# A decoder layer on eight cores: key weights between the query halves, and VectorE rotating keys before queries

## The chip, the cores and the metric

The kernel runs on the 8 cores of one Trainium2 chip. Each core works on one element of the batch and exchanges nothing with the others; they share the chip's memory. The metric is the device time of one execution in microseconds, that of the slowest core. The time of the kernel before is the median of 3 runs.

## The reference

Three sub-layers, each followed by a residual addition and a LayerNorm, on x of shape (8, 128, 512) in float32. The change touches the first alone:

```
q = (x @ Wq) -> 32 heads of 16;  k = (x @ Wk), v = (x @ Wv) -> 8 heads of 16
q, k = rope(q), rope(k)          # [x1*c - x2*s, x1*s + x2*c] on the halves of each head
k_h, v_h = repeat(k, 4), repeat(v, 4)
attn = softmax(causal(q k_h^T / 4));  x = layernorm(x + (attn v_h) @ Wo)
x = layernorm(x + cross_attention(x, [context, x]))    # 32 heads of 128, 4 key heads
x = layernorm(x + base(x) + 2 * lora_experts(x))       # top 2 of 8 experts
```

## The kernel before, in words

Each engine has its program written out by hand in `decoder`: `block.sync` (SP, the DMA issues), `block.gpsimd` (POOL), `block.tensor` (PE), `block.scalar` (ACT), `block.vector` (DVE). The order of the calls in each is the order of the work, and semaphores tie them.

SP's queue. It issues xt (x transposed), then the query weights in quarters (`query_weights(a, half)`: `a` is the half of the heads, `half` the half of the four contraction chunks; L285, semaphore `wq_in[2a+half]`) and the key weights (`wkv` L290, `wk_in`). Two transfers after the first four go out only behind landings: a wait for `wq_in[0]`, then a quarter, a wait for `wq_in[1]`, then the last quarter, a wait for `wk_in`, then the value weights (L297), the context (L298) and the stream of 1 MB blocks of cross-attention weights (`raw`, L307 to L315), whose first block comes in halves.

Self-attention. TensorE projects queries (`project_q(a, chunks)`, L415) into `QB[a]`, keys (`project_k`, L423) into `KEYB` and values (`project_v`, L432). Each of its four contraction chunks of queries is a matmul of 128x256, of keys or values 128x128. VectorE applies the rotary embedding (`rotate`, L975 to L977): `r1 = v * cos`, written beside the source in PSUM, and `r2` in two instructions, one for each half of every head. `rope_q` adds them into `qrot` (L992), `rope_k(half)` into `kpad` (L984) twice, since the keys stand in two copies with zeros in place of every other head, so that a block of 32 rows matches a quadrant. TensorE transposes queries and keys (`transpose_q`, `transpose_k`, L384), ScalarE copies them out of PSUM to `qt` (scaled) and `kt` (L764). `masked` writes the causal mask into the scores' banks (L460); its fourth wave needs the bank of the query transposes, so it waits for `qt_copied`. `scores` (L471) needs `qt_copied` and `kt_copied`. VectorE then takes the negated maxima (L1018), ScalarE the exponentials (L798), TensorE transposes the probabilities (L384), sums and weighs the values (L493) and projects out (L520).

Cross-attention and after. Every weight block is split into a high part (`wh`, L356 on GpSimd for the first eight pieces, L764 on ScalarE for the others) and a low part (`wl`, L358, all 72 on GpSimd), and TensorE multiplies in three passes (L393). A block's slot is loaded again once GpSimd has split it. Then follow the LayerNorm, the experts and the output.

The order on TensorE around the change is this part of its program:

```
            project_q(0, range(C))
            project_k()
            transpose_q(0)
            project_q(1, (0,))
            masked((NS // 2 - 1,))
            transpose_k(0)
            project_q(1, (1,))
            scores(0, range(NS // 2))
            transpose_k(1)
            project_q(1, (2, 3))
            project_v()
```

Of the kernel before, what the change touches and what calls it, by code (L numbers as in the profile page):

```python
# [17 lines left out]
F32 = mybir.dt.float32  # L18
# [3 lines left out]
ALU = mybir.AluOpType  # L22
# [4 lines left out]
P = 128  # L27
B, T, D = 8, 128, 512
C = D // P
# [51 lines left out]
def decoder(nc, x, xt_in, context, sa_wq, sa_wkv, sa_wo, stream, lora, base_b, table, out):  # L81
    with ExitStack() as ctx:
        def sbuf(name, shape, dt=F32, scope=ctx):
            return scope.enter_context(nc.sbuf_tensor(name, shape, dt))
# [39 lines left out]
        xt = sbuf("xt", [P, C, T], F32, sa)  # L124
        rot2 = sbuf("rot2", [P, 4, H // 2, HD], F32, sa)
        qrot = sbuf("qrot", [P, 2, D // 2], F32, sa)
        kpad = sbuf("kpad", [P, 2, 2, NS // 2, 2, HD], F32, sa)
        qt = sbuf("qt", [P, C, T], F32, sa)
        kt = sbuf("kt", [P, 2, 2 * T], F32, sa)
        vpad = sbuf("vpad", [P, KV, 3 * HD], F32, sa)  # L130
# [77 lines left out]
        block = ctx.enter_context(nc.Block())  # L208


        QB, KEYB, VALB, QTB, KTB = bank[0:2], bank[6], bank[0], (bank[5], bank[1]), (bank[0], bank[6])
        SC, WO_ACC = bank[2:6], bank[7]
        KB, VB, KXB, X1B = (bank[4], bank[0]), bank[1], bank[2], (bank[3], bank[5])
        XS, XPT, XO, XQT, XQ, XY = bank[0:2], bank[2:4], bank[4], bank[5], bank[6], bank[7]
# [67 lines left out]
        def _(sp):  # L282
            def query_weights(a, half):
                chunks = slice(half * C // 2, (half + 1) * C // 2)
                sp.dma_start(wq[:, a, chunks, :], sa_wq[a, :, chunks, :]).then_inc(wq_in[2 * a + half], 16)  # L285

            sp.dma_start(xt[:], xt_in).then_inc(xt_landed, 16)
            query_weights(0, 0)
            query_weights(0, 1)
            sp.dma_start(wkv[:, :, 0:KD], sa_wkv[:, :, 0:KD]).then_inc(wk_in, 16)  # L290

            sp.wait_ge(wq_in[0], 16)
            query_weights(1, 0)
            sp.wait_ge(wq_in[1], 16)
            query_weights(1, 1)
            sp.wait_ge(wk_in, 16)
            sp.dma_start(wkv[:, :, KD:2 * KD], sa_wkv[:, :, KD:2 * KD]).then_inc(wv_in, 16)  # L297
            sp.dma_start(cx_raw[:], context).then_inc(cx_in, 16)  # L298
            for n in range(NW):
# [81 lines left out]
        def _(pe):  # L381
            def transpose_blocks(dst, srcs):
                for j, s in enumerate(srcs):
                    last = pe.transpose(dst[:, j * P:(j + 1) * P], s, ident[:])  # L384
                return last
# [41 lines left out]
            def project_v():  # L427

                pe.wait_ge(wv_in, 16)
                pe.wait_ge(kt_copied, 1)  # L430
                for c in range(C):
                    mm = pe.matmul(VALB[:, 0:KD], xt[:, c, :], wkv[:, c, KD:2 * KD], start=(c == 0), stop=(c == C - 1),  # L432
                                   skip_group_check=True)
                mm.then_inc(v_ready, 1)
# [6 lines left out]

            def transpose_k(half):
                pe.wait_ge(roped_k, half + 1)
                transpose_blocks(KTB[half], [kpad[:, half, e].rearrange("p r e d -> p (r e d)") for e in range(2)])\
                    .then_inc(kt_ready, 1)

            def transpose_q(half):

                pe.wait_ge(roped_q, half + 1)
                transpose_blocks(QTB[half], [qrot[:, half, j * P:(j + 1) * P] for j in range(2)]).then_inc(qt_ready, 1)  # L450

            def masked(waves):
# [202 lines left out]
            pe.wait_ge(made, 5)  # L655
            masked(range(NS // 2 - 1))
            add_x(range(C))
            project_q(0, range(C))
            project_k()
            transpose_q(0)  # L660
            project_q(1, (0,))
            masked((NS // 2 - 1,))
            transpose_k(0)
            project_q(1, (1,))
            scores(0, range(NS // 2))
            transpose_k(1)
            project_q(1, (2, 3))
            project_v()
            transpose_probs(0)
            transpose_q(1)  # L670
# [89 lines left out]
        def _(act):  # L760
# [118 lines left out]
            act.dma_start(consts[:], table).then_inc(consts_in, 16)  # L879
            act.wait_ge(made, 13)  # L880
            bring_table(ACT.Exp)
            queries_scaled(0)
            keys_in_blocks()
            exponentials(0)
            exponentials(1)
            probs_copy(0)
# [69 lines left out]
        def _(dve):  # L956
# [11 lines left out]
            def rotate(src, heads, part, beside):  # L968

                v, r1 = (t.rearrange("p (h d) -> p h d", h=heads) for t in (src, beside))  # L970
                r2 = rot2[:, part, 0:heads, :]
                cos = consts[:, C_COS:C_COS + HD].unsqueeze(1).to_broadcast([P, heads, HD])
                nsin = consts[:, C_NSIN:C_NSIN + HALF].unsqueeze(1).to_broadcast([P, heads, HALF])
                sin = consts[:, C_SIN:C_SIN + HALF].unsqueeze(1).to_broadcast([P, heads, HALF])
                dve.tensor_tensor(r1, v, cos, ALU.mult)  # L975
                dve.tensor_tensor(r2[:, :, 0:HALF], v[:, :, HALF:], nsin, ALU.mult)
                link(dve.tensor_tensor(r2[:, :, HALF:], v[:, :, 0:HALF], sin, ALU.mult))  # L977
                return r1, r2

            def rope_k(half):  # L980

                r1, r2 = rotate(KEYB[:, half * KD // 2:(half + 1) * KD // 2], KV // 2, 2 + half, KEYB[:, 2 * KD + half * KD // 2:2 * KD + (half + 1) * KD // 2])
                for e in range(2):
                    last = dve.tensor_tensor(kpad[:, half, e, :, e, :], r1, r2, ALU.add)  # L984
                last.then_inc(roped_k, 1)

            def rope_q(half):

# [138 lines left out]

            dve.wait_ge(made, 6)
            dve.wait_ge(consts_in, 16)
            rope_q(0)  # L1130
            dve.wait_ge(k_ready, 1)
            rope_k(0)
            rope_k(1)
            negated_maximum(0)
            negated_maximum(1)
            rope_q(1)
# [125 lines left out]
```

## Time and profile before

| what | value |
|---|---|
| median of 3 runs | 137.92 us (137.69 to 138.04) |
| profiled execution, its own time | 138.56 us |
| its span, slowest core (core 7) | 136.8 us (cores: 135.1 to 136.8) |
| busy on core 7: PE, DVE, ACT, POOL | 129.3, 86.2, 93.6, 106.0 us |
| granted TensorE clock, mean over the cores' spans | 0.986 to 0.996 |
| chain that ended last, by engine (core 7) | POOL 57%, PE 23%, DMA 12%, DVE 3% |
| query weights, a quarter: 256 KB | 4.4 us from issue to landing (median) |
| key or value weights: 256 KB | 6.0 us |
| 1 MB blocks of the stream | 4.9 us |

The span is from the first to the last instruction of a core. Engines: PE is TensorE's matmul and PEld its weight load, DVE VectorE, ACT ScalarE, POOL GpSimd, SPq the queue of SyncE that issues transfers. The chain of waits is followed back from the last instruction, at each step to what released it; the timeline lists instructions in order of time. Two fp32 matmul instructions make one matmul of the program, so four chunks read x8. Times in these views are microseconds from the core's first instruction.

### The profile page before, as it was taken

The numbers are of one execution on the slowest core, as the hardware profiler recorded it, in microseconds if no ns is written. First come the engines' busy times: TensorE is split into PE (matmuls) and PEld (weight loads), VectorE is DVE, ScalarE is ACT, GpSimd is POOL, SyncE is SP. The second block draws the span as 40 slices with busy tenths as digits, with TensorE's granted clock in tenths as the row PEclk, the third lists the DMA queues.
The fourth block names the chain that finished last, engine by engine and source line by source line (L and its number), as shares of the span: only waits on it lengthen the run. The fifth ranks groups of instructions, "written<-read, shape, count | busy, mean of one in ns | idle before, by whom it ended". The sixth has DMA issues, their size and how long they took to land.

```text
span 136.8 us, 2501 instructions; the slowest of 8 cores (135.1 to 136.8 us)
## 1 busy us (share of the span) xinstructions
PE 129.3 (95%) x846; PEld 104.3 (76%) x846; DVE 86.2 (63%) x209; ACT 93.6 (68%) x228; POOL 106.0 (78%) x109
## 2 busy tenths in 40 slices
PE   7999999999999999999999999999899999999940
PEld 1766767758888888899889988997799888865820
DVE  0054988558313468786686686895878978437752
ACT  4003997837997999996986986969975444325251
POOL 7000349999999999999999999999999999960000
PEclk9999999999999999999999999999999999999998
DMA  3877999997557566647646755844845400000002
GB/s 104 197 172 179 199 363 249 391 307 297 153 192 288 175 175 268 199 129 285 216 134 268 252 122 242 280 144 194 307 125 205 145 0 0 0 5 0 0 0 77
DMA packets 5682, 24.06 MB, mean 176 GB/s; under 512 B 675, under 2 KB 1955, under 8 KB 3366
## 3 DMA queue, kind: packets, MB, share of 16 engines
q1 hardware_dynamic: 5382, 23.75, 53.4%
q10 hardware_dynamic: 288, 0.15, 0.4%
q8 instruction: 7, 0.11, 0.4%
q14 instruction: 5, 0.04, 0.1%
HBM read 23.64 MB, written 0.26 MB: 175 GB/s over the span
## 4 chain that ended last, share of the span: by engine, by line
POOL 57%; PE 23%; DMA 12%; DVE 3%; SPq 2%; issue 1%; ACT 1%
POOL wl L358 53%; PE bank L393 16%; DMA raw<-in_stream 7%; DMA wkv<-in_wkv 4%; POOL wh L356 3%; PE bank L745 3%; PE bank L384 2%; DVE stats L1035 1%; PE bank L738 1%; PE bank L751 1%; PE bank L723 1%; SPq L285 1%; SPq L298 0%; ACT y L950 0%; SPq L297 0%
## 5 line engine op out<-in xcount | busy, mean ns | idle before, releaser
L358 POOL TENSOR_TENSOR wl<-raw,wh 128x512 fp32r<-128x512 f32 x72 | 90.3, 1284 | 0.6
L764 ACT ACTIVATE wh<-raw 128x512 fp32r<-128x512 f32 x64 | 35.5, 630 | 4.1 <-DMA raw<-in_stream 3.3
L764 ACT ACTIVATE xpth<-bank 128x512 fp32r<-128x512 f32 x16 | 9.6, 598 | 12.9 <-PE bank L384 12.9
L393 PE MATMUL bank<-wh,xtl 128*128 128x512 f32 x40 | 17.1, 427 | 0.4 <-POOL wl L358 0.4
L393 PE MATMUL bank<-wl,xth 128*128 128x512 f32 x40 | 15.7, 394 | 0.0
L393 PE MATMUL bank<-wh,xth 128*128 128x512 f32 x40 | 15.7, 394 | 0.0
L1110 DVE TENSOR_SCALAR xp<-bank,xsum 128x256 f32<-128x256 f32 x32 | 14.0, 480 | 0.6
L966 DVE TENSOR_TENSOR xptl<-bank,xpth 128x512 fp32r<-128x512 f32 x16 | 11.0, 687 | 5.3 <-ACT xpth L764 5.2
L852 ACT ACTIVATE bank<-bank,xmax 128x256 f32<-128x256 f32 x32 | 14.3, 448 | 0.0
L1101 DVE TENSOR_REDUCE xmax<-bank 128x2 f32<-128x512 f32 x16 | 11.0, 686 | 3.5 <-PE bank L393 3.4
L393 PE MATMUL bank<-wl,xoh 128*128 128x512 f32 x32 | 13.1, 410 | 0.0
L393 PE MATMUL bank<-wh,xoh 128*128 128x512 f32 x32 | 12.5, 391 | 0.0
L1122 DVE CAST xoh<-bank 128x256 fp32r<-128x256 f32 x16 | 6.8, 423 | 6.9 <-PE bank L393 6.9
L393 PE MATMUL bank<-wh,xol 128*128 128x512 f32 x32 | 10.6, 391 | 0.0
L347 POOL CAST cxh<-cx_raw 128x512 fp32r<-128x512 f32 x1 | 0.6, 609 | 12.6 <-DMA cx_raw<-in_context 12.6
L384 PE MATMUL bank<-ident,xp 128*128 128x128 f32 x64 | 9.6, 273 | 0.0
L393 PE MATMUL bank<-kh,xql 128*128 128x256 f32 x32 | 9.5, 298 | 0.0
L393 PE MATMUL bank<-kh,xqh 128*128 128x256 f32 x32 | 9.0, 283 | 0.0
L393 PE MATMUL bank<-kl,xqh 128*128 128x256 f32 x32 | 9.0, 282 | 0.0
L798 ACT ACTIVATE probs<-bank,smax 128x128 f32<-128x128 f32 x32 | 8.9, 377 | 0.1
L393 PEld LDWEIGHTS bank<-wh,xth 128*128 128x128 f32 x40 | 7.5, 188 | 1.8
L393 PEld LDWEIGHTS bank<-wh,xtl 128*128 128x128 f32 x40 | 7.5, 189 | 1.7 <-POOL wl L358 0.7
(154 smaller groups left out, 286.3 us busy)
## 6 DMA issues: line engine op xcount, KB each, us to landing
raw<-in_stream SPq DMA_DIRECT2D x17, 1024.0 KB, 4.9
raw<-in_stream SPq DMA_DIRECT2D x4, 512.0 KB, 12.5
wq<-in_wq SPq DMA_DIRECT2D x4, 256.0 KB, 4.4
wo<-in_wo SPq DMA_DIRECT2D x1, 1024.0 KB, 13.2
raw<-in_lora SPq DMA_DIRECT2D x1, 528.0 KB, 3.4
wkv<-in_wkv SPq DMA_DIRECT2D x2, 256.0 KB, 6.0
xt<-in_xt SPq DMA_DIRECT2D x1, 256.0 KB, 3.5
cx_raw<-in_context SPq DMA_DIRECT2D x1, 256.0 KB, 7.0
```

The lines of the kernel that those rows point to most:

```text
L356: pool.tensor_copy(piece(wh, n, j), piece(raw, n, j)).then_inc(w_hi_pool, 1)
L358: pool.tensor_tensor(piece(wl, n, j), piece(raw, n, j), piece(wh, n, j).bitcast(F32), ALU.subtract).then_inc(w_split, 1)
L384: last = pe.transpose(dst[:, j * P:(j + 1) * P], s, ident[:])
L393: mm = pe.matmul(o, l, r, start=(first and i == 0), stop=(last and i == len(ops) - 1), skip_group_check=True)
L745: pe.matmul(FFB[a][:, 0:D // 2], x2t[:, c, :], base_rows(c)[:, HALVES[a]], start=(c == 0), stop=False, skip_group_check=True)
L764: return act.activation(o, i, ACT.Copy, scale=scale)
L798: last = act.activation(probs[:, g % 2, i, :], SC[g % len(SC)][:, i * T:(i + 1) * T], ACT.Exp, bias=smax[:, g % len(SC), i:i + 1])
L852: last = act.activation(s, s, ACT.Exp, bias=xmax[:, u % 2, j:j + 1], accum_out=xsum[:, u % 2, 0, j:j + 1])
L966: return dve.tensor_tensor(o, whole, high.bitcast(F32), ALU.subtract)
L1101: dve.tensor_reduce(xmax[:, u % 2, :], XS[u % 2][:, :].rearrange("p (j k) -> p j k", j=2), AX_X, ALU.max, negate=True).then_inc(xmax_set, 1)
L1110: last = dve.tensor_scalar(xp[:, u % 2, j, :], XS[u % 2][:, j * KEYS:(j + 1) * KEYS], xsum[:, u % 2, 1, j:j + 1], None, ALU.mult)
L1122: dve.tensor_copy(xoh[:, u % OUT_SLOTS], XO[:, 0:2 * T]).then_inc(xo_hi, 1)
```

## The change

SP issues the key weights between the two quarters of the first query weights; the waits behind them change places in the same way, and a wait for the key weights now stands in front of the last quarter. TensorE projects two chunks of queries, the keys, the other two chunks, then transposes both key halves, and only then the queries; the first scores follow the mask directly, and three chunks of the second queries follow the scores instead of two. ScalarE copies both key halves before the queries. VectorE rotates both key halves before the first queries. `rotate` writes `r2` in one instruction, through a view whose halves are swapped (the table has sin and -sin side by side), and `rope_k` writes both copies of the keys in one addition, since `kpad` now has the copies one head apart (KV + 1 heads long, every other one written). The bank of the first key transposes is bank 5, which the query transposes use too, so these wait for the first key copy; in return the value projection no longer waits for one.

```diff
@@ -124,7 +124,7 @@
         xt = sbuf("xt", [P, C, T], F32, sa)
         rot2 = sbuf("rot2", [P, 4, H // 2, HD], F32, sa)
         qrot = sbuf("qrot", [P, 2, D // 2], F32, sa)
-        kpad = sbuf("kpad", [P, 2, 2, NS // 2, 2, HD], F32, sa)
+        kpad = sbuf("kpad", [P, 2, 2, KV + 1, HD], F32, sa)
         qt = sbuf("qt", [P, C, T], F32, sa)
         kt = sbuf("kt", [P, 2, 2 * T], F32, sa)
         vpad = sbuf("vpad", [P, KV, 3 * HD], F32, sa)
@@ -208,7 +208,7 @@
         block = ctx.enter_context(nc.Block())
 
 
-        QB, KEYB, VALB, QTB, KTB = bank[0:2], bank[6], bank[0], (bank[5], bank[1]), (bank[0], bank[6])
+        QB, KEYB, VALB, QTB, KTB = bank[0:2], bank[6], bank[0], (bank[5], bank[1]), (bank[5], bank[6])
         SC, WO_ACC = bank[2:6], bank[7]
         KB, VB, KXB, X1B = (bank[4], bank[0]), bank[1], bank[2], (bank[3], bank[5])
         XS, XPT, XO, XQT, XQ, XY = bank[0:2], bank[2:4], bank[4], bank[5], bank[6], bank[7]
@@ -286,14 +286,14 @@
 
             sp.dma_start(xt[:], xt_in).then_inc(xt_landed, 16)
             query_weights(0, 0)
+            sp.dma_start(wkv[:, :, 0:KD], sa_wkv[:, :, 0:KD]).then_inc(wk_in, 16)
             query_weights(0, 1)
-            sp.dma_start(wkv[:, :, 0:KD], sa_wkv[:, :, 0:KD]).then_inc(wk_in, 16)
 
             sp.wait_ge(wq_in[0], 16)
             query_weights(1, 0)
+            sp.wait_ge(wk_in, 16)
+            query_weights(1, 1)
             sp.wait_ge(wq_in[1], 16)
-            query_weights(1, 1)
-            sp.wait_ge(wk_in, 16)
             sp.dma_start(wkv[:, :, KD:2 * KD], sa_wkv[:, :, KD:2 * KD]).then_inc(wv_in, 16)
             sp.dma_start(cx_raw[:], context).then_inc(cx_in, 16)
             for n in range(NW):
@@ -427,7 +427,6 @@
             def project_v():
 
                 pe.wait_ge(wv_in, 16)
-                pe.wait_ge(kt_copied, 1)
                 for c in range(C):
                     mm = pe.matmul(VALB[:, 0:KD], xt[:, c, :], wkv[:, c, KD:2 * KD], start=(c == 0), stop=(c == C - 1),
                                    skip_group_check=True)
@@ -441,12 +440,14 @@
 
             def transpose_k(half):
                 pe.wait_ge(roped_k, half + 1)
-                transpose_blocks(KTB[half], [kpad[:, half, e].rearrange("p r e d -> p (r e d)") for e in range(2)])\
+                transpose_blocks(KTB[half], [kpad[:, half].rearrange("p e r d -> p (e r d)")[:, e * P:(e + 1) * P] for e in range(2)])\
                     .then_inc(kt_ready, 1)
 
             def transpose_q(half):
 
                 pe.wait_ge(roped_q, half + 1)
+                if half == 0:
+                    pe.wait_ge(kt_copied, 1)
                 transpose_blocks(QTB[half], [qrot[:, half, j * P:(j + 1) * P] for j in range(2)]).then_inc(qt_ready, 1)
 
             def masked(waves):
@@ -655,16 +656,16 @@
             pe.wait_ge(made, 5)
             masked(range(NS // 2 - 1))
             add_x(range(C))
-            project_q(0, range(C))
+            project_q(0, (0, 1))
             project_k()
+            project_q(0, (2, 3))
+            transpose_k(0)
+            transpose_k(1)
             transpose_q(0)
             project_q(1, (0,))
             masked((NS // 2 - 1,))
-            transpose_k(0)
-            project_q(1, (1,))
             scores(0, range(NS // 2))
-            transpose_k(1)
-            project_q(1, (2, 3))
+            project_q(1, (1, 2, 3))
             project_v()
             transpose_probs(0)
             transpose_q(1)
@@ -879,8 +880,8 @@
             act.dma_start(consts[:], table).then_inc(consts_in, 16)
             act.wait_ge(made, 13)
             bring_table(ACT.Exp)
+            keys_in_blocks()
             queries_scaled(0)
-            keys_in_blocks()
             exponentials(0)
             exponentials(1)
             probs_copy(0)
@@ -969,20 +970,17 @@
 
                 v, r1 = (t.rearrange("p (h d) -> p h d", h=heads) for t in (src, beside))
                 r2 = rot2[:, part, 0:heads, :]
-                cos = consts[:, C_COS:C_COS + HD].unsqueeze(1).to_broadcast([P, heads, HD])
-                nsin = consts[:, C_NSIN:C_NSIN + HALF].unsqueeze(1).to_broadcast([P, heads, HALF])
-                sin = consts[:, C_SIN:C_SIN + HALF].unsqueeze(1).to_broadcast([P, heads, HALF])
+                cos, sines = (consts[:, o:o + HD].unsqueeze(1).to_broadcast([P, heads, HD]) for o in (C_COS, C_SIN))
+                v4, s4, r4 = (t.rearrange("p h (u d) -> p h u d", u=2) for t in (v, sines, r2))
                 dve.tensor_tensor(r1, v, cos, ALU.mult)
-                dve.tensor_tensor(r2[:, :, 0:HALF], v[:, :, HALF:], nsin, ALU.mult)
-                link(dve.tensor_tensor(r2[:, :, HALF:], v[:, :, 0:HALF], sin, ALU.mult))
+                link(dve.tensor_tensor(r4[:, :, ::-1, :], v4, s4, ALU.mult))
                 return r1, r2
 
             def rope_k(half):
 
                 r1, r2 = rotate(KEYB[:, half * KD // 2:(half + 1) * KD // 2], KV // 2, 2 + half, KEYB[:, 2 * KD + half * KD // 2:2 * KD + (half + 1) * KD // 2])
-                for e in range(2):
-                    last = dve.tensor_tensor(kpad[:, half, e, :, e, :], r1, r2, ALU.add)
-                last.then_inc(roped_k, 1)
+                r1, r2 = (r.unsqueeze(1).to_broadcast([P, 2, NS // 2, HD]) for r in (r1, r2))
+                dve.tensor_tensor(kpad[:, half, :, 0:KV:2, :], r1, r2, ALU.add).then_inc(roped_k, 1)
 
             def rope_q(half):
 
@@ -1127,10 +1125,10 @@
 
             dve.wait_ge(made, 6)
             dve.wait_ge(consts_in, 16)
-            rope_q(0)
             dve.wait_ge(k_ready, 1)
             rope_k(0)
             rope_k(1)
+            rope_q(0)
             negated_maximum(0)
             negated_maximum(1)
             rope_q(1)
```

TensorE's queue from the first query projection to the values, before; `qrot` are rotated queries, `kpad` rotated keys, `kt` and `qt` their transposed copies:

```order
L415 MATMUL bank<-wq,xt 128x256 [waits wq_in1]
L415 MATMUL bank<-wq,xt 128x256
L423 MATMUL bank<-wkv,xt 128x128 [waits wk_in]
L423 MATMUL bank<-wkv,xt 128x128 x3
L384 MATMUL bank<-ident,qrot 128x128 [waits roped_q]
L384 MATMUL bank<-ident,qrot 128x128
L415 MATMUL bank<-wq,xt 128x256 [waits wq_in2]
L460 MATMUL bank<-maskb,identb 128x512 [waits qt_copied]
L384 MATMUL bank<-ident,kpad 128x128 [waits roped_k]
L384 MATMUL bank<-ident,kpad 128x128
L415 MATMUL bank<-wq,xt 128x256
L471 MATMUL bank<-kt,qt 128x256 [waits qt_copied,kt_copied]
```

The same place with the change:

```order
L423 MATMUL bank<-wkv,xt 128x128 [waits wk_in]
L423 MATMUL bank<-wkv,xt 128x128 x3
L415 MATMUL bank<-wq,xt 128x256 [waits wq_in1]
L415 MATMUL bank<-wq,xt 128x256
L384 MATMUL bank<-ident,kpad 128x128 [waits roped_k]
L384 MATMUL bank<-ident,kpad 128x128
L384 MATMUL bank<-ident,kpad 128x128 [waits roped_k]
L384 MATMUL bank<-ident,kpad 128x128
L384 MATMUL bank<-ident,qrot 128x128 [waits kt_copied,roped_q]
L384 MATMUL bank<-ident,qrot 128x128
L415 MATMUL bank<-wq,xt 128x256 [waits wq_in2]
L461 MATMUL bank<-maskb,identb 128x512 [waits qt_copied]
```

The key transposes, one pair ahead of the scores and one behind them before, now both stand ahead of the query transposes, and the mask is the last thing in front of the scores.

VectorE's queue from its start to the first maxima, before (L975 is the product with cos, L976 and L977 the two with sin, L984 and L992 the additions):

```order
L975 TENSOR_TENSOR bank<-bank,consts 128x256 [waits q_ready,consts_in,made]
L976 TENSOR_TENSOR rot<-bank,consts 128x16x8
L977 TENSOR_TENSOR rot<-bank,consts 128x16x8
L992 TENSOR_TENSOR qrot<-bank,rot 128x4x2x32 [waits dve_chain]
L975 TENSOR_TENSOR bank<-bank,consts 128x64 [waits k_ready]
L976 TENSOR_TENSOR rot<-bank,consts 128x4x8
L977 TENSOR_TENSOR rot<-bank,consts 128x4x8
L984 TENSOR_TENSOR kpad<-bank,rot 128x4x16 [waits dve_chain]
L984 TENSOR_TENSOR kpad<-bank,rot 128x4x16
```

With the change:

```order
L975 TENSOR_TENSOR bank<-bank,consts 128x64 [waits k_ready,consts_in,made]
L976 TENSOR_TENSOR rot<-bank,consts 128x4x2x8
L983 TENSOR_TENSOR kpad<-bank,rot 128x2x4x16 [waits dve_chain]
L975 TENSOR_TENSOR bank<-bank,consts 128x64
L976 TENSOR_TENSOR rot<-bank,consts 128x4x2x8
L983 TENSOR_TENSOR kpad<-bank,rot 128x2x4x16 [waits dve_chain]
L975 TENSOR_TENSOR bank<-bank,consts 128x256 [waits q_ready]
L976 TENSOR_TENSOR rot<-bank,consts 128x16x2x8
L990 TENSOR_TENSOR qrot<-bank,rot 128x4x2x32 [waits dve_chain]
```

Six instructions of keys now stand ahead of the queries' three, where the queries' four stood ahead of the keys' ten.

## Rows read from the trace of the kernel before

**Rows 1.** Chain of waits, core 7: start us, us, what.
```profile
9.41 10.03 DMA raw<-in_stream
...
33.55 63.85 POOL wl L358 x51
```

**Rows 2.** Timeline, core 7: start us, us, engine, line, operation, [idle before <-releaser].
```profile
97.44 0.19 PEld L393 LDWEIGHTS bank<-wh,xtl 128*128 128x128 f32 x1 [0.67 <-POOL wl L358]
```

**Rows 3.** Spans and mean granted clock of the cores.
```profile
core 0: 135.9 us, clock 0.989
...
core 7: 136.8 us, clock 0.996
```

**Rows 4.** First cross-attention matmul, timelines of core 0 and core 7.
```profile
30.32 0.80 PE L393 MATMUL bank<-wh,cxl 128*128 128x512 f32 x1
...
30.05 0.80 PE L393 MATMUL bank<-wh,cxl 128*128 128x512 f32 x1
```

**Rows 5.** Chain of waits, core 6, from 0 to 32 us.
```profile
5.97 1.74 PE bank L415 x8
...
10.09 0.39 PE bank L460
...
11.17 1.15 PE bank L471 x16
12.31 0.37 PE bank L384 x2
12.69 0.86 PE bank L415 x4
13.55 0.89 PE bank L432 x8
...
15.95 0.43 PE bank L460 x2
```

**Rows 6.** Timeline, core 6, VectorE.
```profile
7.84 0.43 DVE L975 TENSOR_TENSOR bank<-bank,consts 128x256 f32<-128x256 f32 x1 [7.84 <-PE bank L415]
8.18 0.28 DVE L976 TENSOR_TENSOR rot<-bank,consts 128x128 f32<-128x128 f32 x1
...
8.70 0.42 DVE L992 TENSOR_TENSOR qrot<-bank,rot 128x256 f32<-128x256 f32 x1
9.04 0.22 DVE L975 TENSOR_TENSOR bank<-bank,consts 128x64 f32<-128x64 f32 x1
9.17 0.18 DVE L976 TENSOR_TENSOR rot<-bank,consts 128x32 f32<-128x32 f32 x1
...
9.48 0.35 DVE L984 TENSOR_TENSOR kpad<-bank,rot 128x64 f32<-128x64 f32 x2
9.75 0.22 DVE L975 TENSOR_TENSOR bank<-bank,consts 128x64 f32<-128x64 f32 x1
...
13.59 0.43 DVE L975 TENSOR_TENSOR bank<-bank,consts 128x256 f32<-128x256 f32 x1
```

**Rows 7.** Timeline, core 6, ScalarE.
```profile
9.65 0.38 ACT L764 ACTIVATE qt<-bank 128x256 f32<-128x256 f32 x1 [6.12 <-PE bank L384]
```

**Rows 8.** Timeline, core 6, TensorE's weight loads.
```profile
14.92 0.20 PEld L384 LDWEIGHTS bank<-ident,qrot 128*128 128x128 f32 x2 [0.25 <-DVE qrot L992]
...
15.29 0.20 PEld L384 LDWEIGHTS bank<-ident,probs 128*128 128x128 f32 x2 [0.17 <-ACT probs L798]
```

**Rows 9.** SP's queue after its first wait, core 6, then core 0.
```profile
4.79 0.81 SPq L285 DMA_DIRECT2D wq<-in_wq  x2
7.41 0.55 SPq L297 DMA_DIRECT2D wkv<-in_wkv  x1
...
4.91 1.57 SPq L285 DMA_DIRECT2D wq<-in_wq  x2
8.09 0.55 SPq L297 DMA_DIRECT2D wkv<-in_wkv  x1
```

**Rows 10.** Chain of waits, core 0.
```profile
6.60 1.83 PE bank L415 x8
```

## The prediction

> **What bounds the kernel now.** I read the chain of waits first, since the busy shares (PE 95%) do not say which wait ends last. On the profiled core, core 7, the first cross-attention key rows land at 19.4 us, GpSimd starts on them, and from 33.55 us 51 subtractions follow in a row [rows 1] until TensorE, whose weight load has then waited 0.67 us, gets the one it needs at 97.44 us [rows 2]. From there TensorE and the closing LayerNorm carry the span. So core 7 is bound by the landing of a transfer and by GpSimd's pace, not by self-attention.
>
> The cores are not alike. Core 7 ends at 136.8 us, core 0 at 135.9 [rows 3]. On core 0 no wait for GpSimd is in the chain: the first cross-attention matmul starts at 30.32 us [rows 4], and the core ends 105.6 us later. Core 7 starts it at 30.05, which by the same distance gives 135.65; I put the other 1.15 us down to waits like the one at 97.44, which shows 0.67 of it. Two kinds of core compete for the maximum: those that TensorE carries from the start, where every delay of self-attention reaches the end, and those that GpSimd carries, where a delay of self-attention under about 1 us costs nothing.
>
> The time of the profiled execution is 138.56 us, 1.76 more than its slowest span. The median shown is 137.92, which by the same 1.76 is a slowest span of 136.16: between core 0's and core 7's. In an ordinary run the slowest core is therefore mostly one of the first kind, or only just of the second.
>
> The stretch that the change rewrites I read on core 6, which no transfer holds up. Query projection 5.97, mask matmul 10.09, scores 11.17 [rows 5]; between the first two VectorE rotates the queries, 7.84 to 9.12 [rows 6], and ScalarE copies them, scaled, at 9.65 [rows 7]. Scores start 3.33 us after VectorE does. The keys' rotation starts at 9.04 and takes 0.71 us per half [rows 6], beside this chain.
>
> **The change part by part, for core 6.** Start of VectorE: before it waited for four query chunks, 1.74 us of TensorE [rows 5]. Now for two query chunks (0.87) and four key chunks (0.89, the price of the four value chunks of the same shape [rows 5]): 1.76. So VectorE starts at the same 7.84, as long as the key weights have landed by 5.97 + 0.87 = 6.84.
>
> Rotation of a key half: before, five instructions, 0.71 us from start to start (9.04 to 9.75) [rows 6]. Now the cosine product 0.13 to the next start, one 64-element product 0.22 long like the present 64-element one, 0.03 for the link, and one 128-element addition with 0.20 to the next start, which is what the 128-element product at 8.18 takes (0.52 to the addition at 8.70, less 0.28 + 0.04 for its twin). That is 0.58, for two halves 1.16. These now lie in front of the queries.
>
> Rotation of the queries: 0.34, one 256-element product at 0.43 (the present 256-element one) instead of 0.20 and 0.28, 0.04 for the link, addition 0.42: 1.23 against 1.28 before [rows 6].
>
> From rotated queries to scores: ScalarE's copy starts 0.53 after them (9.12 to 9.65) and takes 0.38, mask matmul 0.06 after it (10.09), and the scores one mask matmul (0.22, half of the pair at 15.95) behind: 1.19 in all [rows 5, 7]. Before, the key transposes and their copy lay behind the mask (10.31 to 11.17), so this leg was 11.17 - 9.12 = 2.05. The key copies are now done during the query rotation, hidden behind VectorE. If that cover went, the two transposes and the copy (0.86) would return. TensorE now waits twice for rotated keys and then for the queries, with one query chunk and the mask queued behind; both are wanted only after ScalarE's query copy. The query transposes also wait for the first key copy, since both use one bank, and that copy ends over 1 us before.
>
> The sum: 1.16 + 1.23 + 1.19 = 3.58 against 3.33. Scores start **0.25 us later**. The 0.86 saved behind the mask and the 0.31 saved by merging (0.26 on the keys, 0.05 on the queries) do not pay for 1.42 us of key rotation that used to run beside the chain and now stands in it.
>
> Bounds of the merged instructions, which no row shows. Cheapest, they cost what one of the two merged parts costs (products 0.18 and 0.28, addition 0.13): 0.47 x 2 + 1.08 + 1.19 = 3.21, or 0.12 earlier. Dearest, they cost both parts, 0.71 x 2 + 1.28 + 1.19 = 3.89, or 0.56 later. I take the value by elements, because the rows follow the element count: 0.34, 0.20, 0.13, 0.10 us from start to start for 256, 128, 64, 32 elements [rows 6].
>
> Here a page speaks for the edit. The Trainium skill, "VectorE: DVE Perf Modes", section "The TRN2 errata — SBUF-src ops pay a fixed extra latency per instruction", gives 120 cycles plus one per element for an operand from PSUM at 0.96 GHz, so each of the five instructions merged away ahead of the scores would save 0.125 us. The rows give a fixed part of about 0.06 us: 0.20 less 128 elements at (0.34 - 0.20)/128. By the page the scores would start at 3.89 - 0.63 = 3.26, that is 0.07 earlier; by the rows 0.25 later. I go by the rows.
>
> After the scores: before, key transposes 0.37 and two query chunks 0.86; now three chunks, 1.29 [rows 5]: +0.06 for TensorE. The second query half is then projected 2.43 + 0.13 = 2.56 us after the scores start, while VectorE is free 2.42 after (13.59) [rows 6], so its rotation starts 0.14 later and is 0.05 shorter: the transposes of these queries, which wait for it at 14.92, move by 0.09. The next transposes wait 0.17 for ScalarE's exponentials at 15.29 [rows 8], which hides most of that; I take +0.05 for the stretch, with 0 and +0.15 as its ends. The value projection no longer waits for a key copy, worth nothing: that copy was done before the scores.
>
> Queue of SP: eight issues before the first key rows, as before, and each wait still stands on the second, third and fourth landing. On core 6 these were at 4.79, about 5.2 (the second of the two issues that take 0.81 together) and 7.41, on core 0 at 4.91, 6.1 and 8.09 [rows 9]. The key weights, in 512-byte runs, were the fourth and came 2.2 and 2.0 us behind the third; the second query half came 0.4 and 1.2 behind the second. In the new order the last query quarter is released by the key weights, so up to 1.8 us later on core 6; its user starts at 12.69 before and about 13.3 now, more than 6 us behind that issue, where a quarter takes 4.4 from issue to landing. The value weights, context and stream go out after the same four landings and the same bytes: taken as unmoved, bounded by 0.5 us either way, since the fourth landing differs by 0.7 between the two cores. GpSimd's instructions are the same, ScalarE's too, with both key copies ahead of the query copy.
>
> **Sum.** A TensorE-carried core: 0.25 + 0.05 = +0.3 us (-0.1 to +0.7 by the bounds). The profiled execution itself: core 0 goes to 136.2, core 7's TensorE side to 135.95, both under GpSimd's 136.8, so 138.56 stays. The median, where the slowest is mostly TensorE-carried, takes most of it: 137.92 + 0.28 = **138.2 us**. A measurement of this kernel can tell about 0.3%, 0.4 us, from no change, so this reads as no change.
>
> **Rivals.** (B) *The key weights land late and TensorE waits between the query halves; slower.* Core 6 needs them at 6.84. By their own 2.2 us they would land at 4.79 + 2.2 = 7.0, a wait of 0.15; landing as late as before (7.41) it would be 0.57. Core 0 needs them at 6.60 + 0.87 = 7.47; they would land at 4.91 + 2.0 = 6.9, no wait, or as late as before at 8.09, a wait of 0.62 [rows 9, 10]. VectorE, all of it behind the key matmuls, moves by the wait one for one. Beyond 0.1 us on the slowest TensorE-carried core the sum passes 0.4 and shows. Time: 138.2 + 0.3 to 0.6, say 138.6 to 138.8. For it: the early core has no margin. Against: the late one, which counts, has 0.5 us.
>
> A page makes this rival smaller. The Trainium skill, "DMA: Bandwidth & Descriptors", section "Why small descriptors are slow (HBM only)", gives some 3 cycles of overhead per packet of 32-byte beats: 19 cycles for 512 bytes against 67 for 2,048, so the key weights would take 13% longer than as many query weights, not 2.2 us against 0.4. Shared out so, they would land 1.4 us behind the second landing on core 6 and 1.7 on core 0, at 6.2 and 6.6, and nobody would wait.
>
> (C) *The stream starts sooner; faster.* With the late issue behind the key weights, the fourth landing has less beside it and comes up to 0.5 us sooner, and so do the first key rows. That helps GpSimd-carried cores alone (136.8 to 136.3 on core 7), and the median only if such a core is its slowest: 137.92 - 0.5 = 137.4. For it: the fourth landing is what the stream waits for. Against: the same bytes, and core 0 at 136.2.
>
> (D) *Merged instructions cost little more than one of their parts.* By the cheapest bound the scores come 0.12 earlier; with the 0.05 behind them 137.85. For it: two short products today cost nearly one fixed latency each. Against: the spacing by elements [rows 6]. The page on VectorE, cited above, comes out beside it.
>
> (E) *The change moves what was hidden.* Where the slowest core of each run is GpSimd-carried, as in the profiled one, nothing shows: 137.95.
>
> **Chances.** Forecast 0.45 (of which 0.07 above 138.33), B 0.25, C 0.10, D 0.10, E 0.10. Faster 0.10, same 0.38 + 0.10 + 0.10 = 0.58, slower 0.32. The range takes in C at its end and B to 138.9: 137.4 to 138.9 us, with a tenth left outside, mostly above.
>
> **What would show it.** In the new profile: VectorE's first instruction 1.9 us behind the first query matmul (more: B); 0.58 us for a key half; scores some 3.6 us after VectorE's start (3.3 or less: D); the first cross-attention matmul on core 6 18.4 to 18.6 us after the scores; no wait of VectorE in front of the first query rotation; GpSimd's first key rows no later than 19.4 us. The forecast is wrong if the scores come no later than before relative to the first query matmul (5.20 us on core 6), if the median moves over 0.4 us, or if the slowest core changes kind.

## The result, and the profile after

| | before | changed |
|---|---|---|
| median of 5 runs | 138.04 us (137.69 to 138.09) | 138.88 us (138.70 to 139.51) |
| ratio | | 1.0074, 95% interval 1.0052 to 1.0096 |
| profiled execution, slowest span | 138.56, 136.8 us (core 7) | 139.51, 137.7 us (core 3) |

The change made the kernel slower, by 0.7% (1.0 us by the ratio, 0.84 by the medians). I had forecast 138.2 us and no change that can be told; what happened is what rival B, at 0.25, describes.

Spans of the changed kernel, against [rows 3]:

```profile
core 0: 137.0 us, clock 0.992
...
core 3: 137.7 us, clock 0.988
core 4: 137.5 us, clock 0.989
...
core 6: 135.9 us, clock 0.996
```

The chain of the slowest core is now TensorE's and not GpSimd's (the page's part on the chain, shares of the span):

```profile
PE 85%; DVE 6%; DMA 5%; issue 1%; ACT 1%; SPq 1%; DVEq 0%
```

Its first pieces, from the chain of waits of core 3 (start, duration, what), are a transfer issued at 1.65 us and landed 7.00 later, and what waits for it:

```profile
1.65 7.00 DMA wkv<-in_wkv
...
8.70 1.17 PE bank L423 x8
...
10.00 0.23 DVE bank L975
```

TensorE's weight loads of that core (timeline; in brackets the idle time before and what ended it) show the wait between the two query halves, 2.46 us:

```profile
5.50 0.73 PEld L415 LDWEIGHTS bank<-wq,xt 128*128 128x128 f32 x4
8.70 0.97 PEld L423 LDWEIGHTS bank<-wkv,xt 128*128 128x128 f32 x8 [2.46 <-DMA wkv<-in_wkv]
9.58 0.52 PEld L415 LDWEIGHTS bank<-wq,xt 128*128 128x128 f32 x3
```

All eight cores have such a wait: 0.25, 0.26, 0.39, 0.46, 0.50, 0.75, 2.29 and 2.46 us. Where the key weights were waited for, they set the end of the core: on six of the eight it comes 129.0 us after the first key weight load. Core 1 (129.34) and core 0 (129.89) lose a little more further on.

Core 6, which ends first, is the one to lay beside [rows 5]. Its weight loads, with a wait of 0.50 us:

```profile
5.70 0.73 PEld L415 LDWEIGHTS bank<-wq,xt 128*128 128x128 f32 x4
6.93 0.97 PEld L423 LDWEIGHTS bank<-wkv,xt 128*128 128x128 f32 x8 [0.50 <-DMA wkv<-in_wkv]
```

Its chain is now:

```profile
6.93 1.17 PE bank L423 x8
...
8.23 0.23 DVE bank L975
...
9.50 0.34 DVE bank L975
...
10.20 0.43 DVE qrot L990
...
10.68 0.44 PE bank L384 x2
...
11.59 0.39 PE bank L461
11.98 1.08 PE bank L472 x16
13.06 1.49 PE bank L415 x6
```

By the timeline query projection started at 5.81 (5.80 before; the chain of [rows 5] counts it from 5.97, where it ends the piece in front). All distances below are taken from the timeline. Core 6's VectorE, ScalarE and the two matmuls in front of the scores in the timeline, against [rows 6, 7]:

```profile
8.23 0.23 DVE L975 TENSOR_TENSOR bank<-bank,consts 128x64 f32<-128x64 f32 x1 [8.23 <-PE bank L423]
8.38 0.21 DVE L976 TENSOR_TENSOR rot<-bank,consts 128x64 f32<-128x64 f32 x1
8.62 0.29 DVE L983 TENSOR_TENSOR kpad<-bank,rot 128x128 f32<-128x128 f32 x1
...
8.83 0.22 DVE L975 TENSOR_TENSOR bank<-bank,consts 128x64 f32<-128x64 f32 x1
...
9.42 0.42 DVE L975 TENSOR_TENSOR bank<-bank,consts 128x256 f32<-128x256 f32 x1
...
9.75 0.42 DVE L976 TENSOR_TENSOR rot<-bank,consts 128x256 f32<-128x256 f32 x1
...
10.20 0.42 DVE L990 TENSOR_TENSOR qrot<-bank,rot 128x256 f32<-128x256 f32 x1
...
11.15 0.38 ACT L765 ACTIVATE qt<-bank 128x256 f32<-128x256 f32 x1 [0.74 <-PE bank L384]
...
11.59 0.39 PE L461 MATMUL bank<-maskb,identb 128*128 128x512 bf16 x1
11.91 0.31 PEld L472 LDWEIGHTS bank<-kt,qt 32*128 32x128 f32 x8 [0.23 <-issue]
```

Four distances matter. From the first query matmul to VectorE 2.42 us (2.04 before). From VectorE to the scores 11.91 - 8.23 = 3.68 (3.33 before). From the scores to the first cross-attention matmul 18.51 (18.43). From there to the end 105.5, as before. The sum is 0.81 later, and the core ends at 135.9 instead of 135.1. On the eight cores of the changed kernel the second distance is 3.67 or 3.68 and the third 18.51 or 18.52, but for 19.04 on core 0; the first runs from 2.29 to 4.39. The first distance, that is the landing, makes most of what differs between cores; core 0 also loses 0.53 us in the third, and the cause of that is open.

### The profile page after: what moved, and what is told of

Same layout as the page of the kernel before. It is cut to its first block, busy times and chain, and to the rows that moved or that the text cites. A ratio compares the mean times of both kernels' runs of the same rounds, so it can differ in the third digit from the quotient of the medians.

```text
span 137.7 us, 2495 instructions; the slowest of 8 cores (135.9 to 137.7 us)
## 1 busy us (share of the span) xinstructions
PE 128.2 (93%) x846; PEld 103.8 (75%) x846; DVE 85.8 (62%) x203; ACT 93.7 (68%) x228; POOL 106.0 (77%) x109
## 4 chain that ended last, share of the span: by engine, by line
PE 85%; DVE 6%; DMA 5%; issue 1%; ACT 1%; SPq 1%; DVEq 0%
PE bank L393 57%; PE bank L384 12%; DMA wkv<-in_wkv 5%; PE bank L494 3%; PE bank L746 3%; PE bank L472 2%; PE bank L521 2%; PE bank L415 1%; DVE stats L1033 1%; PE bank L461 1%; PE bank L739 1%; PE bank L423 1%; DVE share_of L1024 1%; PE bank L431 1%; PE bank L752 1%
```

## The experiments

**Merging undone.** The changed kernel with separate instructions.

```diff
-                link(dve.tensor_tensor(r4[:, :, ::-1, :], v4, s4, ALU.mult))
+                dve.tensor_tensor(r2[:, :, 0:HALF], v[:, :, HALF:], nsin, ALU.mult)
+                link(dve.tensor_tensor(r2[:, :, HALF:], v[:, :, 0:HALF], sin, ALU.mult))
...
-                dve.tensor_tensor(kpad[:, half, :, 0:KV:2, :], r1, r2, ALU.add).then_inc(roped_k, 1)
+                for e in range(2):
+                    last = dve.tensor_tensor(kpad[:, half, e, :, e, :], r1, r2, ALU.add)
```

> The changed kernel with the rotation and the key addition in the old, separate instructions; orders and transfers stay. Theory 1 (the keys' rotation now stands in the chain, so its length counts one for one): a key half goes from 0.59 back to about 0.71 us, the query rotation from 1.20 to 1.28, so the scores start 0.3 us later after VectorE's start (3.98 instead of 3.68) and the time is about 139.2 us, 0.010 above before. Rival (what ends the wait is the landing of the key weights or TensorE, VectorE has slack): scores and time as in the changed kernel, about 138.9.

`kpad` is laid out as in the kernel before. 139.44 us, ratio 1.0100 (1.0075 to 1.0125). VectorE to scores 4.00 us (3.99 to 4.00 on all cores), after them 18.58. The VectorE rows of core 0 carry it: a key half takes 8.42 to 9.14, as in [rows 6], and the queries start at 9.86, 1.44 after VectorE.

```profile
8.42 0.23 DVE L976 TENSOR_TENSOR bank<-bank,consts 128x64 f32<-128x64 f32 x1 [8.42 <-PE bank L423]
8.56 0.18 DVE L977 TENSOR_TENSOR rot<-bank,consts 128x32 f32<-128x32 f32 x1
...
8.87 0.36 DVE L985 TENSOR_TENSOR kpad<-bank,rot 128x64 f32<-128x64 f32 x2
9.14 0.22 DVE L976 TENSOR_TENSOR bank<-bank,consts 128x64 f32<-128x64 f32 x1
...
9.86 0.42 DVE L976 TENSOR_TENSOR bank<-bank,consts 128x256 f32<-128x256 f32 x1
```

So the merged instructions save 0.32 us where the keys' rotation stands in the chain. The whole of it reaches the scores; the ratios differ by 0.0026, which is 0.36 us, but their intervals overlap.

**Merging alone**, in the kernel before (the same edit the other way round).

> The kernel before with the merged VectorE instructions alone (one product with both sines, one addition for both key copies); all orders and transfers as before. Theory 1 (before, the keys' rotation ran beside the chain): only the query rotation counts, 0.08 us shorter, so scores start 3.25 instead of 3.33 us after VectorE and the time is 137.9 to 138.1, no change that can be told. Rival (merging is worth its full 0.4 us wherever it stands): 137.7.

137.91 us, ratio 1.000 (0.9983 to 1.0017). VectorE to scores 3.26 or 3.27 on six cores. With the keys' rotation beside the chain, the same edit is worth 0.06 to 0.07. Theory 1 held in both places by the distances.

**The mask ahead.** The query transposes move to bank 0.

```diff
-        QB, KEYB, VALB, QTB, KTB = bank[0:2], bank[6], bank[0], (bank[5], bank[1]), (bank[5], bank[6])
+        QB, KEYB, VALB, QTB, KTB = bank[0:2], bank[6], bank[0], (bank[0], bank[1]), (bank[5], bank[6])
...
-                if half == 0:
-                    pe.wait_ge(kt_copied, 1)
...
-                        pe.wait_ge(qt_copied, 1)
+                        pe.wait_ge(kt_copied, 1)
...
+            masked((NS // 2 - 1,))
             transpose_q(0)
             project_q(1, (0,))
-            masked((NS // 2 - 1,))
```

> The changed kernel with the query transposes in bank 0 instead of bank 5, so that the fourth mask matmul no longer waits for the query copy and goes ahead of the query transposes. Theory 1 (the mask's 0.3 us stand in the chain between query copy and scores): scores start 0.97 instead of 1.29 us after the queries are rotated, time about 138.6 us. Rival (scores are held by something else, or the cores that count are held by transfers): under 0.1 us of difference, about 138.9.

138.50 us, ratio 1.0046 (1.0027 to 1.0066). VectorE to scores 3.45 on every core (within 0.01): the mask cost 0.23 us, less than the 0.32 that I expected. The intervals of this ratio and of the changed kernel's overlap. In this kernel's timeline of core 7 the mask runs at 9.80, and the scores start 1.00 behind the query transposes instead of 1.23.

```profile
9.80 0.39 PE L459 MATMUL bank<-maskb,identb 128*128 128x512 bf16 x1
10.59 0.44 PE L384 MATMUL bank<-ident,qrot 128*128 128x128 f32 x2 [0.40 <-DVE qrot L988]
10.86 0.60 PE L415 MATMUL bank<-wq,xt 128*128 128x256 f32 x2
11.59 0.93 PE L470 MATMUL bank<-kt,qt 32*128 32x256 f32 x12
```

**Key weights in runs of 2 KB.** Keys and values lie apart in memory, the bytes are the same.

```diff
-        wkv = sbuf("wkv", [P, C, 2 * KD], F32, sa)
+        wkv = sbuf("wkv", [P, 2, C, KD], F32, sa)
...
-        "wkv": _rows_by_chunk(np.concatenate([wk, wv], axis=1)),
+        "wkv": np.ascontiguousarray(np.stack([_rows_by_chunk(wk), _rows_by_chunk(wv)], axis=1)),
```

> The changed kernel with keys and values laid out apart in memory, so that the key weights are 128 runs of 2 KB as the query quarters are, instead of 512 runs of 512 bytes. Theory A (the short runs make the key weights land late): they land 5.2 to 6.9 us on most cores, TensorE's wait between the query halves (0.3 to 2.5 us on all cores of the profiled run) goes, and the time falls by about 0.4 us to 138.5. Rival B (whatever is third in the queue lands that late when all cores load): landing 6.9 to 8.7 as in the changed kernel and time 138.9.

Ratio 1.0041 (1.0008 to 1.0073). Six of eight cores have no wait for the keys and 2.06 us from the first query matmul to VectorE, so without a wait VectorE does start as soon behind the first query matmul as before (2.04). TensorE's weight loads of core 3, with the keys' at 6.70, no bracket:

```profile
5.94 0.73 PEld L415 LDWEIGHTS bank<-wq,xt 128*128 128x128 f32 x4
6.70 1.08 PEld L423 LDWEIGHTS bank<-wkv,xt 128*128 128x128 f32 x8
7.99 0.73 PEld L415 LDWEIGHTS bank<-wq,xt 128*128 128x128 f32 x4 [0.22 <-DMA wq<-in_wq]
```

But core 6 of the same run waited 0.75 us and core 7 2.07, and the profiled execution, 140.14 us, is core 7's. In the three kernels with 2 KB runs 10 of 24 cores wait for the keys; in the three with 512-byte runs in third place and the changed TensorE order (the changed kernel, merging undone, mask ahead) 21 of 24 do. Both theories hold in part. The start of SP's last query quarter, which waits for the third landing, gives that landing for all cores of all profiled runs:

| third in the queue | landings | least, median, most us |
|---|---|---|
| a query quarter (5 kernels) | 40 | 5.2, 6.3, 8.5 |
| key weights, 512-byte runs (4 kernels) | 32 | 6.4, 7.1, 8.7 |
| key weights, 2 KB runs (3 kernels) | 24 | 5.6, 6.5, 9.3 |

Where SP starts the last quarter right behind the one in front of it, the landing came no later than that, and perhaps sooner; so it is in 19 of the 40 of the first line, in 4 of the 24 of the last and in none of the second. The short runs cost about 0.6 us in the median. That is over all cores; kernel by kernel the medians are 6.8 to 7.5 us with short runs and 6.2 to 6.9 with long ones, so they touch. The scatter over cores and executions, 2.3 us with short runs and more without, stays whatever is loaded.

**The new transfer order alone**, in the kernel before; SP's later waits change places as in the changed kernel.

```diff
             query_weights(0, 0)
+            sp.dma_start(wkv[:, :, 0:KD], sa_wkv[:, :, 0:KD]).then_inc(wk_in, 16)
             query_weights(0, 1)
-            sp.dma_start(wkv[:, :, 0:KD], sa_wkv[:, :, 0:KD]).then_inc(wk_in, 16)
...
```

> The kernel before with the new order of the transfers alone: key weights third, second query half fourth, waits as in the changed kernel; TensorE still projects all four query chunks before the keys and VectorE rotates queries first. If the second query half now lands when the fourth transfer does (7.4 to 9.3 us), TensorE waits for it by 0.5 to 2 us on every core and the time rises by about 1 us, to 139. If the fourth place costs a query quarter little because its runs are long (landing by 7 us), it stays within 138.2 to 138.4.

138.80 us, ratio 1.0077 (1.0055 to 1.0098). VectorE to scores 3.33 and then 18.43, as before, while the first query matmul to VectorE takes 2.07 to 4.14 us. On core 5 the second query half is waited for by 2.24 us:

```profile
5.10 0.73 PEld L415 LDWEIGHTS bank<-wq,xt 128*128 128x128 f32 x4
8.08 0.73 PEld L415 LDWEIGHTS bank<-wq,xt 128*128 128x128 f32 x4 [2.24 <-DMA wq<-in_wq]
8.83 1.08 PEld L423 LDWEIGHTS bank<-wkv,xt 128*128 128x128 f32 x8
```

**The old transfer order** in the changed kernel, the same edit taken back.

> The changed kernel with the transfers back in their old order (both query quarters, then the keys; waits on them in that order), while TensorE still projects the keys between the query halves. If the third place brings the key weights in sooner, they now land at 7.4 to 8.4 us instead of 6.9 to 8.7 (median 7.3), TensorE waits 0.4 us longer between the halves and the time rises to about 139.3. If the 512-byte runs make them late in either place, as the landings at third (7.3) and fourth place (7.7) suggest, the time stays within 0.3 us of the changed kernel's 138.9 to 139.0.

139.36 us, ratio 1.0109 (1.0087 to 1.0131). VectorE to scores 3.68 and then 18.51 again; the keys are waited for by 0.38 to 2.49 us on seven cores. So the third place seems to bring the keys sooner, by 0.5 us in the ratio, but the two intervals overlap. The changed program needs its key weights early, and the third place is not early enough.

**Both mended**: mask ahead and 2 KB runs, the two edits above together.

> The changed kernel with both mended: mask ahead of the query transposes and key weights in 2 KB runs. If the parts add up: 2.06 us from the first query matmul to VectorE on cores without a wait, 3.45 to the scores, 18.51 to the first cross-attention matmul, 24.02 in all against 23.80 before; with 0.1 to 0.3 us of waits that are left, 138.3 to 138.6, ratio 1.002 to 1.004. If something else of the change costs time, the ratio stays above 1.004.

138.49 us, ratio 1.0032 (1.0013 to 1.0052). The three distances are 2.06 without a wait, 3.45 and 18.51 (19.02 on one core), as expected, and four cores wait 0.27 to 1.26 us. The distances add up, and the ratio is in the range that was expected.

**One key half first**, with both mends; TensorE transposes the second key half behind the scores, and ScalarE copies it behind the queries.

```diff
             rope_k(0)
-            rope_k(1)
             rope_q(0)
+            rope_k(1)
...
```

> The changed kernel mended in three places: mask ahead of the query transposes, key weights in 2 KB runs, and only the first key half rotated, transposed and copied ahead of the queries, the second behind them. Theory 1: VectorE's start + 0.8 query half projected, + 2.0 queries rotated, + 3.0 scores (3.68 in the changed kernel); with 2.06 us from the first query matmul to VectorE on cores without a wait the time is about 137.7, a little under before. Rival (the key weights ahead of the second query half cost something beyond the wait that is seen): over 138.1.

138.19 us, ratio 1.0021 (0.9997 to 1.0046): neither side can be told, and above the 137.7 that I expected. VectorE to scores is 3.03 on six cores as reckoned; on cores 2 and 5 it is 3.40 and 3.90, and there TensorE waits 0.30 and 0.79 us for the second half of the query weights. Three things eat it: the second pair of key transposes and three query chunks now both follow the scores, which makes 18.69 out of 18.51; four cores wait for the keys, one by 1.69; and with one key half in front the query weights are wanted so early that their landing can be the last.

**Keys before the mask**, from the kernel before with merged instructions.

```diff
-            masked((NS // 2 - 1,))
             transpose_k(0)
+            masked((NS // 2 - 1,))
             project_q(1, (1,))
```

> The kernel before (queries first, old transfers) with the merged VectorE instructions and the first key transposes ahead of the fourth mask matmul instead of behind it. Theory 1: queries rotated at VectorE's start + 1.2, first keys at + 1.8, transposed and copied by + 2.7, mask and one query chunk beside that, scores at about + 2.9 instead of + 3.33; cores that TensorE carries gain 0.4, the median falls to about 137.6. Rival (the slowest core is carried by GpSimd and the landing of the first key rows): 137.9 to 138.0, no change that can be told.

137.82 us, ratio 0.9972 (0.9951 to 0.9994): faster than both kernels, by 0.4 us against before. VectorE to scores 2.93 to 2.95 on five cores, 3.13 to 3.51 on three, which wait for key weights (0.72 and 0.86 us) or for the third query quarter (0.55). The key transposes at 10.58 no longer stand behind the query copy (10.35 to 10.74); only the mask does. Timeline of core 7:

```profile
10.12 0.29 DVE L982 TENSOR_TENSOR kpad<-bank,rot 128x128 f32<-128x128 f32 x1
...
10.35 0.39 ACT L764 ACTIVATE qt<-bank 128x256 f32<-128x256 f32 x1 [6.78 <-PE bank L384]
...
10.58 0.38 PE L384 MATMUL bank<-ident,kpad 128*128 128x128 f32 x2
...
10.80 0.38 PE L460 MATMUL bank<-maskb,identb 128*128 128x512 bf16 x1
...
11.00 0.38 ACT L764 ACTIVATE kt<-bank 128x256 f32<-128x256 f32 x1 [0.27 <-PE bank L384]
...
11.54 0.50 PE L471 MATMUL bank<-kt,qt 32*128 32x256 f32 x4
```

**The same with 2 KB runs.**

> The version with the first key transposes ahead of the mask (2.94 us from VectorE's start to the scores), with keys and values in 2 KB runs besides. If the short runs slow the first transfers as a whole, the fourth landing comes sooner than 7.4 to 8.3 us, and the context and first key rows with it; the median falls to about 137.5. If they only delay the transfer that they are in, nothing changes against 137.8, since nobody waits for the fourth.

138.01 us, ratio 0.9983 (0.9954 to 1.0013). VectorE to scores 2.94; the fourth landing comes at 6.4 to 9.1 us. No gain over the version above can be told, as the second theory says. Two cores wait there for query weights (0.80 and 1.97 us), which this edit does not touch.

**All of it in one sum.** The first column is the three distances on cores without a wait, against 23.80 us before; the second the ratio times 138; the third is what is left between them, which I put down to waits for the first transfers on the slowest core. The intervals of the ratios are 0.2 to 0.3% wide on either side and overlap between neighbours, so of the third column only values above 0.4 us stand clear of the noise; the distances, the same to 0.02 us on nearly every core, are the firm part.

| kernel | without waits | measured | left for waits |
|---|---|---|---|
| changed (2.06 + 3.68 + 18.51) | +0.45 | +1.0 | 0.55 |
| merging undone | +0.84 | +1.4 | 0.55 |
| mask ahead | +0.22 | +0.6 | 0.4 |
| keys in 2 KB runs | +0.45 | +0.6 | 0.1 |
| both mended | +0.22 | +0.4 | 0.2 |
| keys fourth | +0.45 | +1.5 | 1.05 |
| new transfer order alone | 0 | +1.1 | 1.05 |
| one key half first | 0 | +0.3 | 0.3 |
| merging alone | -0.07 | 0 | 0.1 |
| keys before the mask | -0.41 | -0.4 | 0 |
| the same with 2 KB runs | -0.41 | -0.2 | 0.2 |

## Why the prediction failed

**Direction.** I forecast +0.3 us and no change that can be told. The sign was right, the size a third of the measured 1.0 us. By the table above 0.45 of it is there without any wait, where I had 0.30, and 0.55 is waits, where I had nothing. Two terms were at fault, and the first is a step that failed, not a size.

**The landing of the key weights.** The step was "VectorE starts at the same 7.84, as long as the key weights have landed by 6.84", with the judgement in rival B that the late cores, which count, had 0.5 us to spare. I took the keys' share from the spacing of the third and fourth landing on two cores and added it to the second landing: 7.0 and 6.9 us. Measured, they landed at about 6.9 to 8.7. Every core waited, and cores 3 and 4, whose query projection started first (weight loads at 5.50 and 5.51), waited most and became the slowest. The sorting of cores into late and early did not hold from one execution to the next, and one landing says little of the next: SP's issue behind the second landing stands at 4.72 on core 3 and on core 6, and the keys landed at 8.7 on one and 6.9 on the other.

The deadline in this step was wrong as well, which the landing alone would hide. On core 6 the keys came when I had said (6.9 us, for 7.0), and VectorE still started at 8.23 and not at the 7.9 that my sum gives. I had given the key matmuls the 0.89 us of the value matmuls. Behind a wait they take 1.17 in the chain, and VectorE starts 1.30 after their first weight load, on every waiting core of the changed kernel. Without a wait (core 3 above, with 2 KB runs) it starts 2.17 after the first query weight load. The two meet at a key weight load 0.87 after the first query weight load of 5.70: core 6 needed its keys at 6.57 and not at 6.84. B's price, 138.6 to 138.8, was close to what came. With the short runs gone (2 KB) fewer cores wait and the ratio falls from 1.0074 to 1.0041, though these intervals overlap.

The use that I made of a page went wrong too. From the overhead per packet in the Trainium skill, "DMA: Bandwidth & Descriptors", section "Why small descriptors are slow (HBM only)", I had worked out an estimate of 13% for the short runs, and from it landings at 6.2 and 6.6 us on cores 6 and 0. They were 6.9 and 7.1. The 13% itself is not contradicted: from the issue at 1.65 us to the median third landing it is 5.5 us with 512-byte runs and 4.9 with 2 KB, 12% apart. What failed is to count it from the second landing on. The chance of 0.25 for B was too low.

**VectorE to the scores.** Predicted 3.58, measured 3.68, +0.35 instead of +0.25. The key half was right (0.58, measured 0.60 and 0.59), so was the query rotation (1.23, measured 1.20). The last leg was 1.19 by my sum and is 1.29: after the mask the scores start 0.32 us later, not 0.22, since their first weight load stands idle for 0.23 us ("issue") behind the mask. I had halved the 0.43 of the pair at 15.95 in [rows 5], which hid the gap. The weight loads of the kernel before show it, on core 6 behind that pair:

```profile
15.68 0.21 PEld L460 LDWEIGHTS bank<-maskb,identb 128*128 128x128 bf16 x2
16.31 0.73 PEld L471 LDWEIGHTS bank<-kt,qt 32*128 32x128 f32 x8 [0.42 <-issue]
```

The instruction costs were taken from the right rows: the bounds -0.12 to +0.56 were far wider than needed.

On the fixed cost of a VectorE instruction the rows were right against the page. "VectorE: DVE Perf Modes" of the Trainium skill, section "The TRN2 errata — SBUF-src ops pay a fixed extra latency per instruction", gave by my estimate 0.63 us saved by five merged instructions; undoing them costs 0.32, my rows had said 0.31. The measurement decides. Rival D is out.

**After the scores.** Predicted +0.05, measured +0.08. The path was right, its terms too small. On core 6 the second queries' rotation starts 2.68 us after the scores (2.42 before, 2.56 forecast), and their transposes 3.95 after (3.75 before), 0.20 later where I had 0.09. The 0.17 us of waiting for exponentials that followed them is gone and takes up 0.12 of it, as I had said.

**GpSimd's side.** It does not set the end of the changed kernel's slowest core, and every core ends 105.5 to 105.9 us after its first cross-attention matmul; before, core 7 took 106.75 and the others 105.5 to 106.0. It started on the first key rows between 15.3 and 18.6 us, not at 19.5 as on core 7 before. Rival E did not come in this execution: the slowest core changed kind. Rival C (an earlier stream) did not come: the fourth landing was 7.6 to 9.3 us, not sooner than before.

**Where the gain went that the edit could have had.** Merging is worth 0.32 us only inside the chain, and the edit put it there together with the 1.2 us of key rotation that had been hidden. With the keys' rotation left beside the chain and the key transposes ahead of the mask, the kernel with merged instructions wins 0.4 us.

What stays open: why equal first transfers scatter by 2.3 to 3.7 us over cores and executions, so that the landings of 8.5 and 8.7 us on cores 4 and 3 have no cause shown. That short runs land later than long ones, and that keys in third place land sooner than in fourth, is likely and not shown: the intervals overlap.

## What to carry to other kernels

Before swapping two operations on the engine that the chain runs through, ask which of them was hidden: a cheaper form of the hidden one does not pay for moving it in front. A transfer that a chain waits for has to be judged by its latest landing over all cores and several executions, since the slowest core sets the time, and its margin must be larger than that scatter. And when a copy's bank is shared with a mask or another first write, look at what is queued behind the wait: in the kernel with merged instructions, moving one pair of transposes ahead of it brought the scores 0.33 us nearer (3.27 to 2.94), where merging had brought 0.06.

## What the runs showed of the hardware

Merged VectorE products cost by elements: 0.21 us for 64 elements and 0.42 for 256, against 0.22 to 0.23 and 0.42 for the plain products beside them, so the swapped order of the halves in the output view costs nothing that shows. A weight load for 32-row tiles right behind a full-array mask matmul idled 0.23 us before it. Key matmuls that follow a wait for their weights took 1.17 us in the chain, where value matmuls of the same shape without one took 0.89. Transfers of 256 KB, third in the queue of eight cores that load at once, landed anywhere from 5.2 to 9.3 us, and the same transfer of key weights in 2 KB runs from 5.6 to 9.3.
